# Counts of the cut search of attention heads: 256 columns in the first and third sweep and 384 in the first moved from ScalarE to VectorE

**Profiler page.** The page is one execution under the profiler, slowest core; times in us unless marked ns, Lnnn a source line. Parts: engine busy times, 40 slices in busy tenths (PEclk is TensorE's granted clock), DMA queues, the critical chain, the costliest instruction groups (busy, mean ns, idle before and its releaser), DMA issues. The chain is left out here.

```text
span 3146.3 us, 50288 instructions
## 1 busy us (share of the span) xinstructions
PE 2785.3 (89%) x15722; PEld 1522.1 (48%) x15833; DVE 2465.0 (78%) x4664; ACT 1950.1 (62%) x4186; POOL 1626.6 (52%) x3531
## 2 busy tenths in 40 slices
PE   8899999999999999999999989847777777777769
PEld 4455455455454454464554554524444444444434
DVE  5678687697696696695886887749999899998846
ACT  2464554564564564554645534479999999999823
POOL 3236245254263273262362454667777777777503
PEclk9999999999999999999999999957999899899989
DMA  2223122132232132232231230000000000000010
GB/s 90 65 74 103 67 91 91 67 104 78 74 112 90 60 111 77 66 107 76 81 100 67 81 96 1 28 1 1 2 2 2 2 2 2 2 2 2 2 51 28
DMA packets 65803, 169.62 MB, mean 54 GB/s; under 512 B 11776, under 2 KB 19328, under 8 KB 64512
## 3 DMA queue, kind: packets, MB, share of 16 engines
q1 hardware_dynamic: 54448, 115.17, 11.4%
q10 hardware_dynamic: 11088, 51.19, 4.7%
HBM read 161.08 MB, written 5.24 MB: 53 GB/s over the span
## 5 line engine op out<-in xcount | busy, mean ns | idle before, releaser
L2093 ACT ACTIVATE X<-ah_z,ah_trial 128x256 bf16<-128x256 f32 (+6 forms) x896 | 740.0, 844 | 17.0 <-POOL ah_trial L2197 7.5
L1207 ACT ACTIVATE m_mix<-m_mix,m_cs 128x128 f32<-128x128 f32 x1024 | 312.9, 388 | 253.4 <-DMA m_mix<-cs_rows 253.3
L1089 POOL TENSOR_TENSOR m_xdec<-m_xdt,m_decay_out 128x512 f32<-128x512 f32 x112 | 142.8, 1275 | 213.1 <-DVE m_xdt L1333 202.0
L1117 POOL TENSOR_TENSOR m_squares<-m_squares 128x256 f32<-128x256 f32 x128 | 105.2, 822 | 275.8 <-ACT m_squares L1219 275.8
L2268 DVE TENSOR_SCALAR_CACHE_REDUCE X<-ah_z,ah_cut 128x256 bf16<-128x256 f32 (+6 forms) x224 | 193.5, 874 | 54.4 <-POOL ah_cut L2202 54.4
L1013 PE MATMUL m_ps_x<-m_w_out,m_gate 128*128 128x512 f32 x512 | 233.8, 600 | 0.0
L1013 PE MATMUL m_ps_d<-m_w_out,m_gate 128*128 128x512 f32 x512 | 233.5, 599 | 0.0
L2104 ACT ACTIVATE X<-ah_ps_e 128x512 f32<-128x512 f32 (+3 forms) x384 | 191.4, 499 | 53.3 <-PE ah_ps_e L2015 43.6
L2289 DVE MAX8 ah_top<-ah_ps_m 128x8 f32<-128x256 f32 (+6 forms) x224 | 185.4, 828 | 24.4 <-PE ah_ps_m L1979 23.5
L1975 PE MATMUL ah_ps_m<-a_kT,a_qT 128*128 128x512 bf16 (+3 forms) x318 | 106.4, 366 | 103.0 <-DVE tables L2297 102.8
L2093 ACT ACTIVATION_READ_ACCUMULATOR X<-ah_z,ah_trial 128x1 f32 x896 | 195.2, 218 | 0.0
(11 more groups left out here) (325 smaller groups left out, 7445.0 us busy)
## 6 DMA issues: line engine op xcount, KB each, us to landing
m_mix<-cs_rows SPq DMA_DIRECT2D x128, 512.0 KB, 4.5
m_w_proj<-in_w_proj ACTq DMA_DIRECT2D x69, 512.0 KB, 3.3
m_fade<-fade_rows SPq DMA_DIRECT2D x224, 128.0 KB, 2.9
m_w_out<-in_w_out ACTq DMA_DIRECT2D x7, 2048.0 KB, 7.9
X<-in_x SPq DMA_DIRECT2D x8, 256.0 KB, 4.8
m_w_out<-in_w_out SPq DMA_DIRECT2D x1, 2048.0 KB, 10.0
x_away<-X SPq DMA_DIRECT2D x1, 2048.0 KB, 7.3
X<-x_away SPq DMA_DIRECT2D x8, 256.0 KB, 6.0
```

Source lines behind the costliest of these rows:

```text
L1207: act.activation(mix[:, u % 3, h, :], mix[:, u % 3, h, :], ACT.Relu, bias=cs[:, c, h0 + h:h0 + h + 1], scale=-1.0).then_inc(lag_done, 1)
L2093: act.activation(sign[:, at % 2, 0:(t + 1) * P], z[:, h % RING, cols(t)], ACT.Sign, bias=trial[:, h % RING, 0, t - 1:t], scale=-1.0, accum ...
```

**Timings so far.**

| | value |
|---|---|
| time, median of 3 | 3145.94 us |
| the profiled execution's own time | 3148.12 us |
| its span | 3146.3 us |
| PE busy | 2785.3 us (89%) |
| DVE busy | 2465.0 us (78%) |
| ACT busy | 1950.1 us (62%) |
| POOL busy | 1626.6 us (52%) |
| first and last evacuation of a head's tile 0 | 2067.6 us and 2903.4 us |

**Computes.**

```python
draft = einsum('bhqd,bhkd->bhqk', qr, kr) + where(causal_future, neg, 0)
num_remain = max(min(Sq, 128), Sq - int(Sq * 0.9))     # 128 of 1024
_, draft_indices = top_k(draft, num_remain)
mask = full(neg); mask[draft_indices] = 0; mask = where(causal_future, neg, mask)
attn = softmax(einsum('bhqd,bhkd->bhqk', qr, kr) / sqrt(16) + mask)
out = einsum('bhqk,bhkd->bhqd', attn, v)
```

**Modification.** In sweep 0 the counts of tiles 1 and 2 (256 and 384 columns), and in sweep 2 the count of tile 1 (256 columns), are made by VectorE (count_low), at the start of each round's list, after the evacuation of tile 0 and ahead of the first take. VectorE's count is a compare with a sum that begins at -64(t+1); GpSimd doubles it with one more operation in the moves of sweeps 0 and 2, so that it stands for the sum of signs. ScalarE leaves these counts out, and the places of its exponentials are set anew by the counts that it keeps. New tiles are lower and below, and a new semaphore is counted_low.

```diff
@@ -1839,10 +1839,15 @@
     ROWS_TURNED, OUT_TURNED = 2, 5
     LATER = 1
     SWEEPS = ((0, 0), (1, 2), (0, 1), (1, 3))
+    VECTOR_TILES = {0: 2, 2: 1}
     FIRST, LAST = -1, AH + 3
     order = [(n - back, k) for n in range(AH + 1) for back, k in SWEEPS if 0 <= n - back < AH]
     MOVE_AT = {hk: i for i, hk in enumerate(order)}
-    sign_share = np.cumsum([0] + [t + 1 for _ in SWEEPS for t in range(1, NT)])
+    scalar_tiles = lambda k: range(VECTOR_TILES.get(k, 0) + 1, NT)
+    SCALAR_AT = {hkt: i for i, hkt in enumerate((h, k, t) for h, k in order for t in scalar_tiles(k))}
+    VECTOR_AT = {hkt: i for i, hkt in enumerate((h, k, t) for h, k in order if k in VECTOR_TILES
+                                                for t in range(1, VECTOR_TILES[k] + 1))}
+    sign_share = np.cumsum([0] + [(t + 1) * (t in scalar_tiles(k)) for _, k in SWEEPS for t in range(1, NT)])
     sign_share = sign_share / sign_share[-1]
     EXP_BEFORE = [[i for i in range(NCH) if lo <= (i + 0.3) / NCH < hi] for lo, hi in zip(sign_share[:-1], sign_share[1:])]
     ROW_BEFORE = 11
@@ -1868,6 +1873,8 @@
         trial = sb("trial", [P, RING, 2, W])
         bracket = sb("bracket", [P, RING, 2, 2, W])
         signs = sb("signs", [P, RING, W])
+        lower = sb("lower", [P, RING, 2])
+        below = sb("below", [P, 3 * P], BF16)
         side = sb("side", [P, 3, W])
         kept = sb("kept", [P, 2, 2, W])
         moved_in = sb("moved_in", [P, 2, 2, W])
@@ -1906,7 +1913,8 @@
         table_in, set_up = sem("table_in"), sem("set_up")
         s_done, z_done, sampled, stats_done, guessed = (
             sem("s_done"), sem("z_done"), sem("sampled"), sem("stats_done"), sem("guessed"))
-        counted, moved, cut_done, own = sem("counted"), sem("moved"), sem("cut_done"), sem("own")
+        counted, counted_low = sem("counted"), sem("counted_low")
+        moved, cut_done, own = sem("moved"), sem("cut_done"), sem("own")
         take_done, marked, pick_step, pick_done, least_done = (
             sem("take_done"), sem("marked"), sem("pick_step"), sem("pick_done"), sem("least_done"))
         split_done, row_done, rows_done = sem("split_done"), sem("row_done"), sem("rows_done")
@@ -2081,13 +2089,14 @@
         def _(act):
             def count(h, k, t):
 
-                if t == 1 and k == 0:
-                    act.wait_ge(guessed, h + 1)
-                elif t == 1:
-                    act.wait_ge(moved, MOVE_AT[h, k - 1] + 1)
+                if t == scalar_tiles(k)[0]:
+                    if k == 0:
+                        act.wait_ge(guessed, h + 1)
+                    else:
+                        act.wait_ge(moved, MOVE_AT[h, k - 1] + 1)
                 if k == 0:
                     act.wait_ge(z_done, h * NT + t + 1)
-                at = MOVE_AT[h, k] * W + t - 1
+                at = SCALAR_AT[h, k, t]
                 if at >= 2:
                     act.wait_ge(counted, at - 1)
                 act.activation(sign[:, at % 2, 0:(t + 1) * P], z[:, h % RING, cols(t)], ACT.Sign,
@@ -2121,7 +2130,7 @@
                                 exponential(g)
                         if live(n - 2) and at == ROW_BEFORE:
                             row_out(n - 2)
-                        if live(n - back):
+                        if live(n - back) and t in scalar_tiles(k):
                             count(n - back, k, t)
                         at += 1
             for g in range(AH * NCH - LATER, AH * NCH):
@@ -2165,7 +2174,13 @@
             def move(h, k):
 
                 at, r = steps[0], h % RING
-                pool.wait_ge(counted, (MOVE_AT[h, k] + 1) * W)
+                if k in VECTOR_TILES:
+                    low = VECTOR_TILES[k]
+                    pool.wait_ge(counted_low, VECTOR_AT[h, k, low] + 1)
+                    pool.tensor_scalar(signs[:, r, 0:low], lower[:, r, 0:low], 2.0, None, ALU.mult).then_inc(own, 1)
+                    at += 1
+                    pool.wait_ge(own, at)
+                pool.wait_ge(counted, SCALAR_AT[h, k, NT - 1] + 1)
                 pool.tensor_tensor(trial[:, r, 1], signs[:, r], table[:, 2], ALU.subtract).then_inc(own, 1)
                 pool.tensor_tensor(toward[:, 0], table[:, 4], signs[:, r], ALU.subtract).then_inc(own, 1)
                 pool.wait_ge(own, at + 1)
@@ -2277,6 +2292,21 @@
                 dve.tensor_scalar(surplus[:, at % 2], ranks[:], taken_count[:, h, t - 1:t], float(TOPK), ALU.add,
                                   ALU.is_ge).then_inc(pick_step, 1)
 
+            def count_low(h, k):
+
+                if k == 0:
+                    dve.wait_ge(guessed, h + 1)
+                else:
+                    dve.wait_ge(moved, MOVE_AT[h, k - 1] + 1)
+                for t in range(1, VECTOR_TILES[k] + 1):
+                    at = VECTOR_AT[h, k, t]
+                    if k == 0:
+                        dve.wait_ge(z_done, h * NT + t + 1)
+                    if at:
+                        dve.wait_ge(counted_low, at)
+                    dve.tensor_scalar(below[:, 0:(t + 1) * P], z[:, h % RING, cols(t)], trial[:, h % RING, 0, t - 1:t],
+                                      -64.0 * (t + 1), ALU.is_lt, ALU.add, accum_out=lower[:, h % RING, t - 1:t]).then_inc(counted_low, 1)
+
             def pick(h, t):
 
                 at = h * W + t - 1
@@ -2344,6 +2374,10 @@
                     sample(n + 1)
                     evacuate(n + 1, 0)
                     add_sample(n + 1)
+                if live(n) and 0 in VECTOR_TILES:
+                    count_low(n, 0)
+                if live(n - 1) and 2 in VECTOR_TILES:
+                    count_low(n - 1, 2)
                 if live(n - 2):
                     take(n - 2, 1)
                     take(n - 2, 2)
```

**Outcome.** Change in run time: +0.53%.

The changed kernel takes 3161.91 us, the median of 5 runs between 3159.49 and 3166.90 us. The kernel before takes 3146.32 us in its 5 runs (3141.15 to 3147.41). The ratio is 1.0053 with a 95% interval from 1.0038 to 1.0067: about 15.6 us slower. The profiled execution of the changed kernel took 3159.49 us, the lowest of its five, with a span of 3157.7 us.

The account below looks back on a forecast made before the run. ScalarE set the 28.0 us round; VectorE would take over at 28.3 us. Some 28 rounds at 0.3 us more give +8 us, the ends return about 3 us: +5 us, 3151 us, range 3134 to 3164 us.

Parts of the forecast that it names:

- +5 us: Whole kernel: +8 us in the full rounds less about 3 us given back at the ends, to 3151 us.
- The mechanism: Attention-head rounds: ScalarE loses 1.58 us a round, VectorE gains 1.57 us, and the pace passes to VectorE.
- VectorE's busy time: Attention-head rounds: 25.7 us a round plus three counts of 0.48, 0.61 and 0.48 us, together 27.3 us.
- The wait for the cut: VectorE's wait for GpSimd's cut, 1.1 us of its 2.3 us idle a round; the new counts would fill it.
- the 28.3 us: Length of a full round set by VectorE: 28.5 us, less a little waiting on TensorE; 0.3 us more than before.
- 1.2 us of short waits: VectorE's other idle time a round, for its own results and TensorE, expected to stay for the most part.
- +8 us: Some 28 full rounds of the attention heads, each 0.3 us longer.
- The ends: First and last rounds: ScalarE still sets the pace, and the shorter sweeps give back about 3 us.
- The case for the other side: VectorE's TensorE waits shrink with ScalarE's load: idle rest 0.3, round 27.6 us, time 3132 us; faster by over 0.2%: 0.26.

**Why the forecast had the direction right and the size too small.**

The forecast was that ScalarE's list is relieved by 1.58 us a round, that VectorE's grows by as much and takes over the pace, and that the sum is +5 us. Measured were +15.6 us.

- **The mechanism held.** VectorE's list now sets the round. With VectorE's three counts and all of ScalarE's kept, the kernel took 3161.33 us, against 3161.91 us when ScalarE left them out. With the three counts moved as in this change, but two scratch places to write to, which takes out two short gaps, 0.42 us of list a round, it took 3143.49 us. Lifting the counts from ScalarE and making them nowhere took 3119.46 us. So the relief is worth 26.6 us when VectorE pays nothing for it, and nothing once VectorE carries the three counts as this change writes them.
- **VectorE's busy time came out right, in part by luck.** The forecast was 25.7 us plus 1.57 us for the counts, 27.3 us a round. Over the 27 rounds from the take of head 2 to that of head 29 VectorE is busy 25.8 us a round before and 27.3 us after, so the counts added 1.48 us. The 1.57 us were the sum of three whole durations, but a count that does not wait starts 0.08 us before the one ahead ends. Without gaps the three take 1.33 us of the list, start to start; as written they take 1.75 us. The wait for the cut vanished, as forecast.
- **The step that missed in the steady rounds is the 28.3 us.** The forecast first had 28.5 us (busy 27.3 plus 1.2 us of short waits), then took 0.2 us off because waiting on TensorE would shrink. It did shrink, from 8.1 to 4.7 us in 450 us for the pick's maxima, 0.2 us a round. But a new wait came in its place that the forecast had not counted: all three counts wrote to one scratch tile, so the second and third each waited for the one ahead, 0.20 us per gap by the starts in the timeline. The sum of 28.5 us, left alone, would have been nearly the measured 28.44 us, but by chance: what the old waits lost, the new ones gave. The step from 28.0 to 28.3 us in 28 rounds gave +8 us; measured are 28.08 to 28.44 us, +10.3 us in 29 rounds.
- **The ends were mis-sized.** They were to give back 3 us. The emptying gave 2.7 us, but the filling cost 2.0 us. There VectorE, which takes its work in a fixed order, waits for a trial that GpSimd has not moved yet, and the evacuations of the next head stand behind it. Timeline of VectorE in the filling, first the kernel before, then the changed one:

```profile
2091.43 0.41 DVE L2259 TENSOR_SCALAR_CACHE_REDUCE ah_z<-ah_ps_z 128x256 f32<-128x256 f32 x1
```

```profile
2099.28 0.48 DVE L2307 TENSOR_SCALAR_CACHE_REDUCE ah_below<-ah_z,ah_trial 128x256 bf16<-128x256 f32 x1 [3.56 <-POOL ah_trial L2212]
...
2099.68 0.42 DVE L2274 TENSOR_SCALAR_CACHE_REDUCE ah_z<-ah_ps_z 128x256 f32<-128x256 f32 x1
```

  The count at 2099.28 us had waited 3.56 us for GpSimd, and the evacuation behind it starts at 2099.68 us, where the same one started at 2091.43 us before. One round later there is such a wait of 4.08 us. That these waits make up the 2.0 us is read from their place in the list; no run took them out alone.
- **The profiled pair does not show all of it.** The rounds give 10.3 us, the ends cost 2.0 and give 2.7 us, and 1.9 us lie ahead of the heads, where nothing was changed: together, before rounding, the 11.4 us between the spans. The medians are 15.6 us apart, since the profiled execution of the changed kernel lay 2.4 us under its median and that of the kernel before 1.8 us above. Which stage these 4.2 us are in stays open. So of the 10.6 us by which the +5 us fell short, the rounds are 2.3 us, the ends with the later start 4.1 us, and the difference between profiled executions and medians 4.2 us.
- **The case for the other side did not come true.** It had VectorE's idle time shrink to 0.3 us a round with ScalarE's load. It is 1.1 us in the changed kernel, and 0.8 us where the counts have two places to write to.

The main cause of the +15.6 us is therefore that 1.75 us a round were put on VectorE, which had only 1.07 us a round to spare in its wait for the cut. Its waits for TensorE fell as well, from 9.7 to 5.3 us between 2400 and 2850 us or 0.27 us a round, and 1.75 - 1.07 - 0.27 = 0.41 us is near the 0.36 us by which the round grew. The part that tips the balance is the 0.42 us in which counts wait for one another over a shared scratch tile: without it the change is level with the kernel before, at 3143.49 for 3146.01 us, a ratio of 0.9994 with an interval that contains 1. Moving only one count of 256 columns adds 0.40 us to VectorE's list, start to start. It fits into the spare time and made the kernel 18.4 us faster.

The Trainium skill, VectorE: DVE Perf Modes, section The DRAIN you can't avoid, tells of a chain of eight tensor_copy operations on VectorE in which a semaphore after each costs nothing extra, and its section Rules for kernel authors advises to minimise the count of chained operations and not the semaphores. The runs here differ for operations with an accumulated output: the wait of one count for the one ahead costs 0.20 us from the start of the accumulator's read, against 0.00 us without it, and with two such waits taken out of each round the kernel was 18.4 us faster, of which the gaps themselves are some 12 us (0.42 us in each of 29 rounds). Here the measurement decides.

**What to carry to other kernels.**

When work moves from the engine that sets the pace to one that is nearly as full, compare what the receiver gains in list time (start to start, its new waits included) with its idle time that is a wait for the slower engine. Here 1.75 us against 1.07 us was a loss and 0.40 us a gain. With 1.33 us it came out level and not as a loss, as the receiver's other waits shrank too, so the comparison is a first guide and not a price. Move in small doses, since one count of three gave 18.4 us and all three lost 15.6 us. Give small operations of one engine that only need a place to write scratch output their own places, so that no ordering wait stands between them.

**What the runs showed of the hardware.**

A VectorE count that waits on a semaphore for the count ahead starts 0.20 us after the read of that one's accumulator has started, 0.12 us after the read's end (2520.10 + 0.08 to 2520.30). Without that wait it starts at the same time as the read (2514.26 and 2514.26). The same shape occupies the two engines for different times: 256 columns take 0.40 us of VectorE from start to start (2513.86 to 2514.26 us with two places to write to) and 0.49 us of ScalarE (2506.85 to 2507.34 us in the kernel before).

Taking a single count of 0.49 us from ScalarE shortened the round by 0.77 us (28.08 to 27.31 us). Over the 27 rounds from the take of head 2 to that of head 29 ScalarE's busy time fell from 27.45 to 26.99 us a round, 0.46 us, and its exponentials' waits for TensorE from 17.2 to 8.4 us in all, 0.33 us a round; the round is 0.79 us shorter by these two takes. Why its waits shrink by so much when one count leaves was not tried.
